# Two stages of a small graph network, run one after the other or as one pipeline of 22 steps

### What is the reference?

```python
# x: (64, 128, 128), adj: (64, 128, 128)
def _layernorm(x, axis=-1, eps=1e-05):
    m = jnp.mean(x, axis=axis, keepdims=True)
    v = jnp.var(x, axis=axis, keepdims=True)
    return (x - m) / jnp.sqrt(v + eps)

def _L0_gnn_ref(x, adj, weight, bias):
    support = jnp.einsum('bni,io->bno', x, weight)
    out = jnp.einsum('bnm,bmo->bno', adj, support)
    return out + bias

def _moe(tokens, router_w, w1, b1, w2, b2):      # 8 experts, top 2
    logits = tokens.astype(jnp.float32) @ router_w.astype(jnp.float32).T
    probs = jax.nn.softmax(logits, axis=-1)
    rw, re = jax.lax.top_k(probs, TOP_K)
    rw = rw / jnp.maximum(rw.sum(-1, keepdims=True), 1e-12)
    combine = jnp.zeros((N, E), tokens.dtype).at[jnp.arange(N)[:, None], re].set(rw)
    out = tokens
    for e in range(E):
        h = jax.nn.gelu(tokens @ w1[e] + b1[e], approximate=False)
        y = h @ w2[e] + b2[e]
        out = out + combine[:, e:e + 1] * y
    return out

x = x + _L0_gnn_ref(_layernorm(x), adj, L0_gnn_weight, L0_gnn_bias)
x = x + _L0_ffn_ref(_layernorm(x), ...)          # _moe on all tokens
x = x + _L1_gnn_ref(_layernorm(x), adj, nodemask, ...)
x = x + _L1_ffn_ref(_layernorm(x), ...)
```

### Which lines change?

The stages ahead of the first mixture become one loop of 22 steps, written out. Step s does the first graph stage for group s (s below 16) and the second normalization for group s - 6. The statistics are finished in four chunks of 16 graphs (4 groups) for each of the two normalizations, at fixed steps. x is loaded in five pieces, between the loads of adj. The second normalization writes to XM, which lies in the tiles of hl, instead of XN, and its transposes use one PSUM bank instead of two; the transposes of adj too. The router's choice is cut into 19 small operations for each half of the graphs: the first half in steps 14 and 15, its gates stored after step 16, the second half after the last step and between the gatings of the mixture's first group, its gates stored ahead of group 6. Casts of weights move into the steps. What comes after the first mixture's first groups is unchanged but for the numbers of the later finishing steps.

```diff
--- before.py
+++ after.py
@@ shared names and tiles @@
-        lg = [ZT[:, 0, :], sb("gates", [128, B * E]), ZT[:, 1, :], adj_in[:, 3, :]]
+        gates = sb("gates", [128, B * E])
+        lg = [sb(f"lg{i}", [128, HB * E]) for i in range(3)]
...
-        gateT = XN[:, 0, :]
-        gateT_parts = XN[:, 1, :].bitcast(fp16).rearrange("p (i n) -> p i n", i=2)
+        HB = B // 2
+        gateT = sb("gateT", [128, HB * E])
+        gateT_parts = sb("gateT_parts", [128, 2, HB * E], fp16)
...
+        XM = hl[:, :, :].rearrange("p a c -> p (a c)").bitcast(fp32).rearrange("p (a c) -> p a c", a=2)
...
-        X_CHUNKS = (0, 1, G // 4, G // 2 + 1, G)
+        X_CHUNKS = (0, 1, 4, 8, 12, G)
+        LN_TURNS = ((1, 0), (1, 1), (2, 0), (1, 2), (2, 1), (1, 3), (2, 2), (2, 3))
+        DELAY = 6
+        STEPS = G + DELAY
+
+        def ln_turn(which, c):
+            return LN_TURNS.index((which, c)) + 1
...
@@ sync @@
+            load_x(0)
+            load_x(1)
             for c in credits:
                 sp.sem_inc(c.sem, c.free)
...
-
+            for g in range(4):
+                load_adj(g)
+            load_x(2)
...
+            for g in range(4, 8):
+                load_adj(g)
+                if g % 2:
+                    load_x(g // 2 + 1)
...
+            def store_gates(h):
+                sp.wait_ge(gates_saved, 3 * (h + 1))
...
+                sp.wait_ge(gates_stored, 16 * 3 * (h + 1))
...
+            store_gates(0)
+            adj_turned.wait(sp, G)
             for i in range(4):
...
+            for lo, hi in ((1, 3), (3, G // 2)):
+                if lo == 3:
+                    store_gates(1)
+                with sp.Fori(lo, hi) as it:
...
@@ gpsimd @@
...
-
-            with g_.Fori(0, G // 2) as it:
-                for p in range(2):
-                    g = it * 2 + p
-                    n2_act.wait(g_, g + 1)
-                    n2_dve.wait(g_, g + 1)
-                    g_.tensor_tensor(tile(X, g, 1, GW), tile(X, g, 1, GW), XN[:, p, :], ALU.add).then_inc(n2_added.sem, 1)
-
...
+            n1_bias(0)
+            for s in range(STEPS):
+                if s + 1 < G:
+                    n1_bias(s + 1)
+                if 0 <= s - DELAY + 1 < G:
+                    n2_add(s - DELAY + 1)
...
+            n2_added.wait(g_, G)
...
@@ scalar @@
...
-            sqrt(2)
-            act.wait_ge(ln_ready, 2)
...
-            with act.Fori(0, G // 4 - 1) as it:
-                for q in range(4):
-                    n2_norm(it * 4 + (q + 1), (q + 1) % 2)
-                    n2_high(it * 4 + q, q % 2)
...
+            def exp_second(h):
+                at = slice(h * HB, (h + 1) * HB)
+                act.wait_ge(exp_in, h + 1)
+                act.activation(small[3][:, at], small[1][:, at], ACT.Exp, scale=1.0 / WS).then_inc(exp_out, 1)
...
+            n1_norm(0)
+            save_adj(0)
+            n1_norm(1)
+            save_adj(1)
+            save_z(0)
+            for s in range(STEPS):
+                if s >= 5 and s % 4 == 1 and s // 4 - 1 < 4:
+                    sqrt(ln_turn(2, s // 4 - 1), chunk_cols(s // 4 - 1))
+                if s + 2 < G:
+                    n1_norm(s + 2)
+                if s + 1 < G:
+                    save_z(s + 1)
+                if s in (1, 5, 9):
+                    sqrt(ln_turn(1, s // 4 + 1), chunk_cols(s // 4 + 1))
+                if s + 2 < G:
+                    save_adj(s + 2)
+                if s == 3:
+                    small_weights()
+                    act.wait_ge(split_low, 1)
+                if s == 12:
+                    act.wait_ge(big_loaded, BIG_LOADS)
+                    highs((w1h[:, :], w1raw))
+                if s == 14:
...
+                if s == 15:
+                    exp_second(0)
+                if 0 <= s - DELAY < G:
+                    n2_high(s - DELAY)
+                if 0 <= s - DELAY + 1 < G:
+                    n2_norm(s - DELAY + 1)
+                if s == 18:
...
+            exp_second(1)
...
@@ vector @@
-                dve.wait_ge(x_loaded[c], 16)
-                for g in range(lo, hi):
-                    group_stats(g).then_inc(own_stats, 1)
-            done_stats += G
-            dve.wait_ge(own_stats, done_stats)
-            finish_stats(1)
...
+            def begin_chunk(which, c):
+                dve.wait_ge(x0_stats if which == 1 else x1_stats, (c + 1) * 4)
+                begin_finish(chunk_cols(c))
+
+            def end_chunk(which, c):
+                end_finish(ln_turn(which, c), chunk_cols(c))
...
+                halves = bank(6 + h).rearrange("p (b i e) -> p b i e", i=2, e=E)
+                if i == 0:
+                    dve.wait_ge(logits_made, h + 1)
+                    own(dve.tensor_copy(v3(L), halves[:, :, 0, :]))
...
+            def save_gates(h):
+                turned = bank(6 - h)[:, 0:HB * E]
+                dve.wait_ge(gates_turned, h + 1)
+                dve.tensor_copy(gateT_parts[:, 0, :], turned).then_inc(gates_saved, 1)
+                dve.tensor_copy(gateT[:, :], turned).then_inc(gates_saved, 1)
+                dve.wait_ge(gates_saved, 3 * h + 1)
+                dve.tensor_tensor(gateT_parts[:, 1, :], turned, gateT_parts[:, 0, :], ALU.subtract).then_inc(gates_saved, 1)
+
+            for g in range(4):
+                x0_group(g)
+            begin_chunk(1, 0)
+            end_chunk(1, 0)
+            n1_norm(0)
+            n1_norm(1)
+            for s in range(STEPS):
+                if s + 2 < G:
+                    n1_norm(s + 2)
+                for g in ((2 * s + 4, 2 * s + 5) if s < 2 else (s + 6,)):
+                    if g < G:
+                        x0_group(g)
+                if s in (1, 5, 9):
+                    begin_chunk(1, s // 4 + 1)
+                if s < G:
+                    n1_add(s)
+                if s >= 5 and s % 4 == 1 and s // 4 - 1 < 4:
+                    end_chunk(2, s // 4 - 1)
+                if 1 <= s <= G:
+                    x1_group(s - 1)
+                if s >= 4 and s % 4 == 0 and s // 4 - 1 < 4:
+                    begin_chunk(2, s // 4 - 1)
+                if s in (1, 5, 9):
+                    end_chunk(1, s // 4 + 1)
+                if s == 4:
+                    dve.wait_ge(prep_hi, 1)
+                    low(router[:, E:2 * E], cols[:, B:B + E], router[:, 0:E])
+                    dve.sem_inc(prep_done, 1)
+                if 0 <= s - DELAY < G:
+                    n2_low(s - DELAY)
+                if 0 <= s - DELAY + 1 < G:
+                    n2_norm(s - DELAY + 1)
+                if s == 14:
+                    for i in range(9):
+                        router_step(0, i)
+                if s == 15:
+                    for i in range(9, 19):
+                        router_step(0, i)
+                if s == 16:
+                    save_gates(0)
+                if s == 18:
+                    own(dve.tensor_tensor(wTl[:, :], wT_scaled[:, :], wTh[:, :], ALU.subtract))
...
+            for i in range(9):
+                router_step(1, i)
...
             for k in range(E):
                 gate_hidden(k, k, 0, 1)
-
...
+                if k < 5:
+                    router_step(1, 9 + 2 * k)
+                    router_step(1, 10 + 2 * k)
                 elif k == 5:
...
-                elif k >= 6:
...
+                if k == 7:
+                    save_gates(1)
...
@@ tensor @@
+            def turn_adj(g):
+                pe.wait_ge(group_loaded[g % 4], (g // 4 + 1) * 16)
+                adjT_saved.wait(pe, g)
                 for j in range(T):
-                    ins = pe.transpose(bank(q % 2)[:, j * N:(j + 1) * N], adj_in[:, q, j * N:(j + 1) * N], ident[:, :])
+                    ins = pe.transpose(bank(0)[:, j * N:(j + 1) * N], adj_in[:, g % 4, j * N:(j + 1) * N], ident[:, :])
...
+            def n2_turn(g):
+                n2_act.wait(pe, g + 1)
+                n2_dve.wait(pe, g + 1)
+                n2l_saved.wait(pe, g)
+                for j in range(T):
+                    ins = pe.transpose(bank(1)[:, j * N:(j + 1) * N], XM[:, g % 2, j * D:(j + 1) * D], ident[:, :])
+                ins.then_inc(n2_turned.sem, 1)
+
...
+            def turn_gates(h):
+                pe.wait_ge(gates_made, h + 1)
+                for q in range(2):
+                    ins = pe.transpose(bank(6 - h)[:, q * 128:(q + 1) * 128],
+                                       gates[:, (h * 2 + q) * 128:(h * 2 + q + 1) * 128], ident[:, :])
+                ins.then_inc(gates_turned, 1)
...
+            for s in range(STEPS):
+                if s + 1 < G:
+                    g0_z(s + 1, (s + 1) % 2)
+                if s + 3 < G:
+                    turn_adj(s + 3)
+                if s < G:
+                    g0_out(s, s % 2)
+                if s == 2:
+                    prepare()
+                if s == DELAY:
+                    pe.wait_ge(prep_done, 1)
+                if 0 <= s - DELAY + 1 < G:
+                    n2_turn(s - DELAY + 1)
```

(187 more changed lines are left out.)

229 lines of the change are left out of this document (75 added, 154 removed).

### Where does the old version spend its time?

The page is one execution under the profiler, slowest core; times in us unless marked ns, Lnnn a source line. Parts: engine busy times, 40 slices in busy tenths (PEclk is TensorE's granted clock), DMA queues, the critical chain, the costliest instruction groups (busy, mean ns, idle before and its releaser), DMA issues.

```text
span 619.7 us, 16699 instructions
## 1 busy us (share of the span) xinstructions
PE 484.6 (78%) x4565; PEld 391.1 (63%) x4566; DVE 420.2 (68%) x1055; ACT 416.6 (67%) x796; POOL 297.0 (48%) x269
## 2 busy tenths in 40 slices
PE   0199687036999999999967999635279999999990
PEld 0199666014666666666646877523169999899990
DVE  3658777927777777777774799978734446556465
ACT  4189677424888888888887888368424477675764
POOL 4545266505788888888862566546400111110100
PEclk9999855577999999999998999855569999999996
DMA  8524600055457476565500000000000001001013
GB/s 243 152 86 108 189 2 0 1 184 193 139 174 232 145 196 213 166 222 161 205 1 1 2 0 0 0 0 0 1 1 1 2 1 51 17 24 43 0 52 85
DMA packets 46464, 51.01 MB, mean 82 GB/s; under 512 B 5106, under 2 KB 28002, under 8 KB 46434
## 3 DMA queue, kind: packets, MB, share of 16 engines
q1 hardware_dynamic: 45504, 50.35, 26.4%
q10 hardware_dynamic: 932, 0.33, 0.3%
HBM read 45.96 MB, written 4.72 MB: 82 GB/s over the span
## 4 chain that ended last, share of the span: by engine, by line
PE 66%; DVE 14%; issue 7%; ACT 5%; DMA 4%; DVEq 1%; POOL 1%; SPq 1%; ACTq 0%; POOLq 0%
PE PS L1225 31%; PE PS L1340 14%; PE PS L1503 5%; PE PS L1252 3%; DMA X<-in_x 3%; DVE stats L783 3%; PE PS L1457 3%; PE PS L1292 2%; PE PS L1260 2%; ACT XN L491 2%; DVE frac L1004 2%; PE PS L1232 1%; DMA adj_in<-gate_rows 1%; DVE XN L799 1%; ACT adjT L712 1%
## 5 line engine op out<-in xcount | busy, mean ns | idle before, releaser
L593 ACT ACTIVATE PS<-PS,cols 128x512 f32<-128x512 f32 x128 | 84.7, 662 | 40.5 <-PE PS L1225 33.8
L1340 PE MATMUL PS<-w2h,hh 128*128 128x128 f16 x512 | 96.8, 225 | 15.1 <-POOL hl L422 14.8
L1340 PE MATMUL PS<-w2l,hh 128*128 128x128 f16 x512 | 96.2, 224 | 0.0
L1340 PE MATMUL PS<-w2h,hl 128*128 128x128 f16 x512 | 96.1, 224 | 0.0
L422 POOL TENSOR_TENSOR hl<-XN,hh 128x512 f16<-128x512 f32 x64 | 77.3, 1209 | 34.7 <-ACT hh L599 33.8
L422 POOL TENSOR_TENSOR hl<-ZT,hh 128x512 f16<-128x512 f32 x64 | 74.1, 1158 | 24.0 <-ACT hh L599 20.2
L1340 PEld LDWEIGHTS PS<-w2h,hh 128*128 128x128 f16 x512 | 51.4, 100 | 54.0 <-POOL hl L422 33.6
L491 ACT ACTIVATE XN<-X,nmr,rstd 128x128 f32 (+1 forms) x188 | 78.6, 484 | 7.0 <-DVE adjT L1057 3.7
L701 ACT ACTIVATE adj_in<-PS 128x512 f32<-128x512 f32 x64 | 38.2, 597 | 61.9 <-PE PS L1225 61.9
L457 POOL COPY hh<-XTh 128x512 f16 x16 | 9.9, 619 | 124.6 <-PE PS L1225 124.6
L1225 PE MATMUL PS<-raw,hT 128*128 x512 | 67.9, 276 | 1.1 <-issue 1.1
(11 more groups left out here) (253 smaller groups left out, 1330.8 us busy)
## 6 DMA issues: line engine op xcount, KB each, us to landing
adj_in<-gate_rows SPq DMA_DIRECT2D x8, 1024.0 KB, 8.3
hT<-gate_rows SPq DMA_DIRECT2D x8, 1024.0 KB, 7.0
raw<-gate_rows SPq DMA_DIRECT2D x8, 1024.0 KB, 9.0
spread<-gate_rows SPq DMA_DIRECT2D x8, 1024.0 KB, 6.7
adj_in<-in_adj SPq DMA_DIRECT2D x16, 256.0 KB, 2.6
out_dram<-X SPq DMA_DIRECT2D x16, 256.0 KB, 2.3
raw<-in_L_ffn_w SPq DMA_DIRECT2D x2, 512.0 KB, 5.0
raw<-in_L_ffn_W SPq DMA_DIRECT2D x1, 1024.0 KB, 8.7
```

The source lines that it names most:

```text
L593: act.activation(bank(gated_banks[k % 4]), bank(k % 2), ACT.Gelu, bias=cols[:, B + E + k % E:B + E + k % E + 1], scale=1.0 / WS).then_inc( ...
L1340: ins = pe.matmul(o, a[:, k % 4, s], c[:, w], start=(k == 0 and j == 0 and i == 0), stop=False, skip_group_check=True)
```

### What were the times without the change?

| | us |
|---|---|
| median of 3 runs | 619.26 |
| lowest and highest run | 618.31, 622.47 |
| the profiled execution, its own time | 621.52 |
| its span in the profile | 619.7 |
| PE busy | 484.6 (78%) |
| DVE busy | 420.2 (68%) |
| ACT busy | 416.6 (67%) |
| POOL busy | 297.0 (48%) |

### What was expected?

The prediction took VectorE (DVE) to bound the joined pipeline. The first down product would come near 124 us instead of 140, so 619 - 16 + 2 = 605 us; it forecast 604 us, range 590 to 618.

### Did it help?

The edit cost 9.9% of the run time.

The changed kernel takes 680.54 us (679.04 to 682.0), the kernel before beside it 618.78 us. The ratio is 1.0985, with a 95% interval of 1.0941 to 1.1028: slower by 10%.

The account below looks back on a forecast made before the run.

Parts of the forecast that it names:

- The start: Ahead of the loop: a quarter of the 16.73 us load of x, statistics, one chunk; step 0 at about 17 us.
- the length of a step: Full step of the joined loop: some 4.2 us of VectorE's work, taken as about 4.3 us with waits.
- Steps 5 to 15: Joined loop: about 4.3 us each with waits (to 48 us), plus 8 for finishing chunks and 7 for router (to 96).
- Steps 0 to 4: First steps of the loop: about 3.3 us each, reaching 33 us.
- The rival: Joined loop: TensorE at half clock, 6.7 us a step, 26 us more, 631 us; slower by over 1% given 0.09.
- The tail: Last six steps, second normalization only: transpose, two saves and a norm through one bank, 3.3 us each, to 116 us.
- The 7 us: Router's first half, counted inside the eleven steps that end at 96 us: 7 us.
- The router and the gates: After the loop: half of the router's first part and first gating add 8 us; first down product near 124, not 140.
- Behind the first down product: First mixture: router work put between the first gatings gives back 1 to 2 us of the gain.

### Why was the prediction wrong?

The prediction was 604 us (its sum gives 605), 15 us faster, with a range of 590 to 618 us. The kernel took 680.5 us.

**The main cause.** Up to the first mixture each engine now takes its work for two stages from one queue in one fixed order, and that order closes a ring: z (the product of adj and the normalized x), save of z, save of adj, transposes of the next adj, graph output, its add, statistics, low part and normalization of another group, its transposes, next z. Almost nothing in the ring overlaps, so a step costs the sum of it, mostly 9 to 11.5 us while both parts run, while the busiest engine, TensorE, has 6.0 us to do in a step of 10 and VectorE 3.6. VectorE waited 52.5 us, over 62 to 158 us, for graph outputs with work behind that did not need them. With one call of ScalarE (the save of adj ahead of the save of z) and three of VectorE (finish of the second statistics, low part and normalization ahead of the add) given another place, and no work changed, the kernel took 637.4 us: 43.2 of the 61.8 us of loss came back. The call of ScalarE by itself brought 659.8 us, the three of VectorE by themselves 646.9 us. The Trainium skill, "PSUM — Partial Sum Buffer", section "Engine vs sequencer instructions", says that the queues of ScalarE, VectorE and GpSimd are strictly first in, first out, and that matmuls start in program order; the trace agrees in that the low part never passed the waiting add.

**The start was nearly right.** Loading x in small pieces was to bring step 0, the first of the 22, to about 17 us. The first z came at 18.7 us, step 0 at 21.3 us, and the first graph output was added at 25.5 us instead of 36.9 us.

**The step that failed: the length of a step.** The prediction summed VectorE's work in a full step to 4.2 us and took that for the step's length, "with waits" 4.3. The work was not put too low: a full step of the changed kernel has 3.6 us of it (71.01 to 81.12 us). With the four calls moved, one full step did take 4.3 us, with VectorE busy throughout (64.46 to 68.76 us); that it met the figure so closely is in part luck, as one normalization took 1.11 us in it instead of 0.34. What was missed is that a busy time is the length of a step only if that engine never stands behind a wait with other work in its queue. Steps 5 to 15, eleven of them, were put at 63 us with chunks and router; from the add of step 5 (60.7 us) to that of step 15 (157.3 us), ten step lengths, it took 96.6 us, and ten of the nineteen router operations of the first half still lay behind. The first steps missed in the same way. Steps 0 to 4 were put at 3.3 us each and took 7 us each (25.5 to 60.7 us), before any second normalization. In the first of them ScalarE's square root for the next chunk stands in its queue ahead of the save of adj, and TensorE's transposes wait 3.53 us for that save, until 29.85 us.

**The rival named the wrong way to be slow.** It said that TensorE would fall to half clock and then bound the step with 6.7 us of work, 631 us in all. It did fall: the granted clock was 0.50 from 60 to 100 us. But TensorE did not bound the step, being busy 6.0 us of 10; the low clock only lengthened its share of the ring. Filling its waits with thrown-away matmuls, 17 a step, held the clock at 1.00 from 60 to 120 us, and the kernel took 662.3 us, 18 us less; a step was still 7.3 us. So most of the loss was not the clock's, and with the four calls moved the clock rose to 0.80 and 0.83 (60 to 80 and 80 to 100 us) unaided. The Trainium skill, "TensorE: Matmul & The Clock Gate", section "HAM oscillation — how this bites in real kernels", describes such a loop of idle gaps and a throttled clock; the traces agree in that TensorE, busy 21.7 us of the 40 from 60 to 100 us, had 0.50, and with its gaps filled 1.00.

**The tail: its plain steps were right, the whole was put too short.** Steps 16 to 21, which have only the second normalization, were put at 3.3 us each. The last five low parts are 3.0 to 4.0 us apart. But from the last add to the last low part it took 30 us instead of 20, since 10.6 and 4.8 us went to the steps with the rest of the router's first half and its gates in them. The 7 us set down for the router's first half stood in the steps ahead.

**The router and the gates were right in kind.** From the last low part to the first down product it took 33.5 us before and 11.7 us after (187.4 to 199.1), against 8 forecast. This gain of 22 us is real, and was buried under the 81 us by which the end of the transposes moved. Behind the first down product the kernel lost 1.6 us (479.5 to 481.1 us in the profiles), against 1 to 2 forecast.

**What stays open.** With the four calls moved the kernel is still 2.8% slower than before (1.0259 to 1.0297), 17.6 us above the 619.7 us of the kernel before beside it, and its first down product comes at 155.5 us, 15 us later. The long steps that are left are those that finish chunks of statistics, carry the router's first half or cast weights on ScalarE, and VectorE still waits 15.6 us, over 62 to 117 us, for ScalarE's save of the high part. A step of the second part alone takes 3.1 us instead of 1.8; its transposes now have one bank instead of two, but no run gave them the second bank back, so that this is the reason is not shown. How the 17.6 us divide among these and the lower clock was not measured. The Trainium skill, "Perfetto Trace Analysis", section "Optimization Strategy", says that interleaving stages bound by different engines may improve a kernel. Here it gained nothing with the order as written: the same kernel with the second part put behind the first took 671.2 us against 680.5. Whether the interleaving gains once the four calls are moved was not tested, as the two parts were not run apart in that order.

### What carries over to other kernels?

Before two stages are joined in one loop, follow one step around all engines in the order of their queues, and add up the ring: the step is the longest ring where that is longer than the busiest engine's work. What served here was to put, in each queue, work on a group whose inputs are ready ahead of work that waits for this step's last product, and a save that frees a bank ahead of one that is needed later. When all engines of a stretch are half idle, look for the longest wait that has ready work behind it. Moving a call adds no work, and here moving four gave back 43 us. Then look again: the next wait of the ring may stand in another queue.

### What did the runs show of the hardware?

The busy share of a stretch of 20 us did not tell its clock. The kernel before was granted 0.50 from 80 to 100 us with TensorE busy 16.76 us; the kernel with the four calls moved was granted 0.83 over the same stretch with 13.23 us, and the one with 17 thrown-away matmuls a step 1.00 with 15.98 us. The shares are not of equal work: the eight instructions of z take 1.9 us at 0.50 and 1.14 us at 1.00. How the idle time is cut into pieces differs between them; which property decides was not tested.

A matmul of 128x128 by 128x128 in f32 shows as two instructions and took 0.22 us at full clock (20 in 4.47 us). So 28 thrown-away matmuls a step, meant to fit into TensorE's waits, were longer than these: TensorE was busy for all of 100 to 120 us, and the kernel took 677.7 us instead of the 662.3 us with 17.

Two operations of VectorE on 128x256 took 1.38 and 2.22 us in the router's first half of the changed kernel, where most others of their shape took 0.42. The one of 2.22 us ran from 164.58 to 166.80 us and GpSimd's subtraction for w2l from 164.34 to 166.53; the one of 1.38 us started at 160.25 us, beside GpSimd's add to X from 160.03 to 161.34 us. The Trainium skill, "SBUF — State Buffer", section "Who interferes with whom", says that a VectorE operation with two inputs in SBUF contends with a GpSimd operation that reads SBUF. These rows agree; no run isolated it, and another such operation took 0.42 us beside GpSimd's scaling of raw at 163.67 us.
